# Cross-attention in a one-core decoder layer: score blocks 20 ahead, shifts added from PSUM two blocks ahead, four residual buffers

**Profile.** One profiled execution on the slowest core, in us unless ns is written; L12 is line 12 of the kernel. 1 busy time (PEld: TensorE's weight loads), 2 busy tenths in 40 slices (PEclk: granted clock), 3 DMA queues, 4 the chain that ended last, 5 costly groups with the idle time before them and its releaser, 6 DMA issues.

```text
span 1221.0 us, 17222 instructions
## 1 busy us (share of the span) xinstructions
PE 1162.9 (95%) x6432; PEld 941.3 (77%) x6432; DVE 862.7 (71%) x1292; ACT 551.7 (45%) x866; POOL 519.3 (43%) x443
## 2 busy tenths in 40 slices
PE   6999999999989999999999988887999999999998
PEld 5877777777767888888888866666888887888886
DVE  6676684784675658775767886663799887788875
ACT  5454454454353455553554433442443444444431
POOL 1256764754754112223225445331545752444431
PEclk9999999999989999999999998899999999999999
DMA  8010010101125343333253321301611111511101
GB/s 292 2 39 32 19 53 36 44 36 70 34 105 190 104 178 107 101 125 119 81 178 114 129 86 59 102 30 48 211 52 53 52 52 44 181 53 52 52 18 70
DMA packets 53570, 103.88 MB, mean 85 GB/s; under 512 B 4848, under 2 KB 17136, under 8 KB 52464
## 3 DMA queue, kind: packets, MB, share of 16 engines
q1 hardware_dynamic: 53488, 102.78, 25.4%
HBM read 85.99 MB, written 16.78 MB: 84 GB/s over the span
## 4 chain that ended last, share of the span: by engine, by line
PE 78%; DVE 10%; ACT 4%; POOL 4%; issue 3%; DMA 1%; SPq 0%; ACTq 0%; DVEq 0%; POOLq 0%
PE work L190 15%; PE work L192 14%; PE work L191 14%; PE score L190 4%; PE score L192 4%; PE score L191 4%; PE score L2530 4%; PE score L2532 4%; PE score L2531 4%; PE score L1157 2%; PE work L2530 2%; PE work L2532 2%; PE work L2531 2%; PE score L1171 1%; DVE fxt L2357 1%
## 5 line engine op out<-in xcount | busy, mean ns | idle before, releaser
L1510 POOL TENSOR_TENSOR x_acc<-x_acc,x_pr 128x512 f32<-128x512 f32 x56 | 84.2, 1503 | 190.5 <-ACT x_pr L1579 190.5
L2205 POOL TENSOR_TENSOR hid<-fg,hid 128x512 fp32r<-128x512 f32 x48 | 84.4, 1778 | 108.4 <-ACT hid L2272 108.4
L509 POOL TENSOR_TENSOR probs<-probs,band 128x544 f32<-128x544 f32 (+1 forms) x64 | 89.9, 1406 | 87.7 <-ACT probs L640 87.4
L190 PE MATMUL score<-pt_h,cn_h 128*128 128x512 f32 x256 | 103.8, 406 | 9.0 <-DVE pt_l L1691 8.8
L1691 DVE TENSOR_TENSOR pt_l<-x_pr,pt_h 128x512 fp32r<-128x512 f32 x64 | 82.4, 1287 | 41.8 <-ACT pt_h L1583 41.8
L192 PE MATMUL score<-pt_h,cn_l 128*128 128x512 f32 x256 | 101.7, 397 | 0.0
L191 PE MATMUL score<-pt_l,cn_h 128*128 128x512 f32 x256 | 101.6, 397 | 0.0
L190 PE MATMUL work<-x_q_h,ct_h 128*128 128x512 f32 x256 | 100.4, 392 | 0.0
L191 PE MATMUL work<-x_q_l,ct_h 128*128 128x512 f32 x256 | 99.8, 390 | 0.0
L192 PE MATMUL work<-x_q_h,ct_l 128*128 128x512 f32 x256 | 99.7, 389 | 0.0
L2530 PE MATMUL score<-fxt,w_hl 128*128 128x512 f32 x236 | 93.6, 397 | 5.9 <-ACT m L2256 5.0
(11 more groups left out here) (255 smaller groups left out, 3113.3 us busy)
## 6 DMA issues: line engine op xcount, KB each, us to landing
ct_raw<-in_ctx_t SPq DMA_DIRECT2D x32, 512.0 KB, 4.7
cn_raw<-in_ctx_n SPq DMA_DIRECT2D x32, 512.0 KB, 3.9
w_stage<-in_wg_t SPq DMA_DIRECT2D x12, 512.0 KB, 4.0
w_stage<-in_wu_t SPq DMA_DIRECT2D x12, 512.0 KB, 3.8
wd_raw<-in_wd_t SPq DMA_DIRECT2D x12, 512.0 KB, 3.7
x_in<-in_x SPq DMA_DIRECT2D x16, 256.0 KB, 2.8
xs<-in_x SPq DMA_DIRECT2D x4, 1024.0 KB, 5.3
x_scratch<-xs SPq DMA_DIRECT2D x4, 1024.0 KB, 4.7
```

The lines of the kernel that those rows point to most:

```text
L190: pe.matmul(out, hi_s, hi_m, start=first, stop=False)
L509: PL.tensor_tensor(probs[:, n % 2, :, 0:w], probs[:, n % 2, :, 0:w], band[:, c0:c0 + w].unsqueeze(1).to_broadcast([P, HPG, w]), ALU.mult). ...
L1510: nc.gpsimd.tensor_tensor(acc[:], acc[:], pr[:, j % 2, :], ALU.add).then_inc(acc_done, 1)
L2205: PL.tensor_tensor(hid[:, q, 1, :], g[:, q, :], hid[:, q, 0, :].bitcast(F32), ALU.subtract).then_inc(hidl_done, 1)
```

**Timings so far.**

| | us |
|---|---|
| median of 3 runs | 1227.72 |
| lowest, highest | 1224.91, 1228.27 |
| profiled execution | 1222.69 |
| its span | 1221.0 |
| TensorE matmul busy in the span | 1162.9 (95%) |
| VectorE busy | 862.7 (71%) |
| ScalarE busy | 551.7 (45%) |
| GpSimd busy | 519.3 (43%) |
| mean granted TensorE clock | 0.982 |

**Reference program.**

```python
def _L0_xattn_ref(query_source, key_source, value_source, Wq, bq, Wk, bk, Wv, bv):
    q = query_source @ Wq + bq
    k = key_source @ Wk + bk
    v = value_source @ Wv + bv
    scores = jnp.einsum('bqd,bkd->bqk', q, k)
    attn = jax.nn.softmax(scores, axis=-1)
    return jnp.einsum('bqk,bkd->bqd', attn, v)
...
x = x + _L0_attn_ref(_layernorm(x), ...)
x = x + _L0_xattn_ref(_layernorm(x), ctx_1024, ctx_1024, ...)
x = x + _L0_ffn_ref(_layernorm(x), ...)     # silu(x Wg) * (x Wu), times Wd
```

**Change tried.** Scores run 20 blocks ahead of the weighted sums instead of 18; two more blocks are made ahead of the loop. ScalarE no longer copies the spread shift into SBUF: VectorE adds it straight from PSUM, in one of the banks 2 and 3 by the group's parity, and does so for block j + 2 in iteration j, after the maxima. Maxima, shift and spread are made at blocks 12 to 14 of a group, not 14 and 15. The memory of the two shift tiles becomes two more residual buffers; all four rows of a group are loaded from block 12 on, and GpSimd adds the bias from block 13 on. The third group's projections go to blocks 2, 4, 6 and 9 of the last group instead of 1 to 4. Feed-forward statistics, norms, token differences, weight pieces and transposes are placed anew.

```diff
@@ -50,10 +50,10 @@
 LATE = (7, 15)
 NCHAIN = 11
 NR = 4
-LEAD = 18
+LEAD = 20
 SRING = 20
 FIRST = 12
-TURN_AT = {NS * CK - CK + 4: 0, NS * CK - CK + 6: 1, NS * CK - CK + 9: 2, NS * CK - CK + 12: 3, NS * CK - CK + 13: 4}
+TURN_AT = {NS * CK - CK + 3: 0, NS * CK - CK + 5: 1, NS * CK - CK + 8: 2, NS * CK - CK + 11: 3, NS * CK - CK + 13: 4}
 NTURN = len(TURN_AT)
 
 
@@ -125,8 +125,7 @@
     yield from (("c", 4), ("c", 5), ("c", 6), ("o", s, 0), ("o", s, 1), ("c", 7), ("o", s, 2), ("y", s, 0), ("c", 8),
                 ("o", s, 3), ("y", s, 1), ("c", 9), ("y", s, 2), ("c", 10), ("c", 11), ("y", s, 3))
     yield from (("c", j) for j in range(12, CK))
-    yield from (("z", s, 0), ("mt",), ("z", s, 1), ("mb",), ("z", s, 2), ("z", s, 3))
-    yield from (("c", j) for j in range(CK, LEAD))
+    yield from (("z", s, 0), ("mt",), ("z", s, 1), ("z", s, 2), ("z", s, 3))
 
 
 class Ring:
@@ -135,9 +134,9 @@
     def __init__(self, sem, work):
         self.work, self.order = work, list(ring_uses())
         self.nth = {key: n for n, key in enumerate(self.order)}
-        self.filled, self.act_freed, self.dve_freed, self.sc_copied, self.m_done, self.mb_copied = (
-            sem(n) for n in ("filled", "act_freed", "dve_freed", "sc_copied", "m_done", "mb_copied"))
-        kind = {"v": self.act_freed, "z": self.act_freed, "c": self.sc_copied, "mt": self.m_done, "mb": self.mb_copied}
+        self.filled, self.act_freed, self.dve_freed, self.sc_copied, self.m_done = (
+            sem(n) for n in ("filled", "act_freed", "dve_freed", "sc_copied", "m_done"))
+        kind = {"v": self.act_freed, "z": self.act_freed, "c": self.sc_copied, "mt": self.m_done}
         self.freed_by = [kind.get(key[0], self.dve_freed) for key in self.order]
         self.taken = []
 
...
@@ -731,10 +730,6 @@
                         if n == 14:
                             out_hi(group(s, 2))
                     if s == NS - 1:
-                        if n == FIRST - 2:
-                            wait_filled(act, ("v", s, 1, ST - 1))
-                            cross.act_query(act, 0, 0)
-                            cross.act_query(act, 0, 1)
                         if n in (FIRST - 1, FIRST, FIRST + 2):
                             cross.act_ct(act, (n - FIRST + 2) // 2 if n >= FIRST else 0)
                         for j in context_parts(s, n):
@@ -745,6 +740,10 @@
                         norm1(s + 1, n - 3)
                     if n in (7, 8, 9, 10) and s:
                         norm2(s - 1, n - 7)
+                    if s == NS - 1 and n == FIRST - 2:
+                        wait_filled(act, ("v", s, 1, ST - 1))
+                        cross.act_query(act, 0, 0)
+                        cross.act_query(act, 0, 1)
                     if n == 7:
                         exp(s, 8)
                         heads_hi(s, 3)
@@ -789,12 +788,14 @@
             query(s, 0)
             cross.act_ct(act, 9)
             query(s, 1)
-            cross.act_shift(act, 0)
             query(s, 2)
             query(s, 3)
-            cross.act_probs(act, 0)
             cross.act_scores(act, 16)
             cross.act_scores(act, 17)
+            cross.act_ct(act, 10)
+            cross.act_probs(act, 0)
+            cross.act_scores(act, 18)
+            cross.act_scores(act, 19)
             cross.act(act)
 
         @block.vector
@@ -1010,9 +1011,8 @@
                             turned("y", s - 1, t, x2t_h, x2t_l, y_hi)
                             constant(s - 1, t)
                     if s == NS - 1:
-                        if n == FIRST - 2:
-                            cross.dve_query(dve, 0, 0)
-                            cross.dve_query(dve, 0, 1)
+                        if FIRST - 2 <= n < FIRST:
+                            cross.dve_query(dve, 0, n - FIRST + 2)
                         if n in (FIRST - 1, FIRST, FIRST + 2):
                             cross.dve_ct(dve, (n - FIRST + 2) // 2 if n >= FIRST else 0)
                         for j in context_parts(s, n):
@@ -1064,8 +1064,12 @@
             cross.dve_shift(dve, 0)
             cross.dve_ct(dve, 9)
             cross.dve_sub(dve, 0)
+            cross.dve_sub(dve, 1)
+            cross.dve_maxima(dve, 17)
+            cross.dve_ct(dve, 10)
             cross.dve_probs(dve, 0)
-            cross.dve_maxima(dve, 17)
+            cross.dve_maxima(dve, 18)
+            cross.dve_maxima(dve, 19)
             cross.dve(dve)
 
         @block.tensor
@@ -1287,10 +1291,11 @@
             project_query(s, 0)
             cross.pe_maxima(pe, 0)
             project_query(s, 1)
-            cross.pe_shift(pe, 0)
             project_query(s, 2)
             project_query(s, 3)
-            for j in range(CK, LEAD):
+            cross.pe_scores(pe, CK)
+            cross.pe_shift(pe, 0)
+            for j in range(CK + 1, LEAD):
                 cross.pe_scores(pe, j)
             cross.pe(pe)
 
...
@@ -1333,8 +1338,8 @@
     pt_l = put("pt_l", 112640, [P, 2, SEQ], F32R)
     pr = put("x_pr", 116736, [P, 2, SEQ])
     acc = put("x_acc", 121344, [P, SEQ])
-    xr = [put("xr0", 123392, [P, D]), put("xr1", 209408, [P, D])]
-    shifts = [put("x_shifts0", 125440, [P, SEQ]), put("x_shifts1", 152064, [P, SEQ])]
+    xr = [put(f"xr{i}", offset, [P, D]) for i, offset in enumerate((123392, 209408, 125440, 152064))]
+    NXR = len(xr)
     spread = put("x_spread", 154112, [P, ST, P])
     wv_h = put("wv_h", 160256, [P, DK, D], F32R)
     wv_l = put("wv_l", 168448, [P, DK, D], F32R)
...
@@ -1385,10 +1389,10 @@
     oth_done = sem("oth_done")
     otl_done = sem("otl_done")
     y_ready = sem("y_ready")
-    xr_landed = [sem(f"xr_landed{i}") for i in range(2)]
+    xr_landed = [sem(f"xr_landed{i}") for i in range(NXR)]
     xb_done = sem("xbv_done")
     x2_done = sem("x2_done")
-    x2_stored = [sem(f"x2_stored{i}") for i in range(2)]
+    x2_stored = [sem(f"x2_stored{i}") for i in range(NXR)]
 
     cn_v = ctx_n.rearrange("b (t p) d -> b p t d", p=P)
     wv_v = wv.rearrange("(k p) n -> p k n", p=P)
@@ -1399,7 +1403,11 @@
         return s_first[:, n, :] if n < CK else s_more[:, n - CK, :]
 
     def s_bank(j):
-        return ring.bank(("c", j)) if j < LEAD else work[:, j % 2, :]
+        return ring.bank(("c", j)) if j < CK else work[:, j % 2, :]
+
+    def shift_bank(g):
+
+        return 3 - g % 2
 
     def cn_slot(m):
 
@@ -1409,7 +1417,10 @@
     CT_AT = {2 * n - LEAD - 2: n for n in range(LEAD // 2 + 1, NPIECES)}
     Q_AT = {CK * g - LEAD + 2 * h - 6: (g, h) for g in range(2, NS) for h in range(2)}
     WV_AT = {3: 0, 5: 1}
-    RESULT_AT = {CK * (g + 1) + 1 + t: ST * g + t for g in range(NS - 1) for t in range(ST)}
+    WEIGHTS_AT = {CK * (NS - 1) + 6: 0, CK * (NS - 1) + 7: 1, CK * (NS - 1) + 10: 2}
+    RESULT_AT = {CK * (g + 1) + 1 + t: ST * g + t for g in range(NS - 2) for t in range(ST)}
+    RESULT_AT.update({CK * (NS - 1) + i: ST * (NS - 2) + t for t, i in enumerate((2, 4, 6, 9))})
+    RESIDUAL_AT = {CK * (g + 1) - 3 + t: ST * g + t for g in range(NS) for t in range(ST) if g < NS - 1 or t < 3}
 
     def accs(j):
 
@@ -1437,13 +1448,13 @@
         sp.dma_start(cn_raw[:, m % 2], cn_v[b][:, 2 * p:2 * p + 2, :]).then_inc(cn_landed[m % 2], 16)
 
     def load_xr(sp, n):
-        if n >= 2:
-            sp.wait_ge(x2_stored[n % 2], 16 * (n // 2))
-        sp.dma_start(xr[n % 2][:], x1_dram[P * n:P * n + P, :]).then_inc(xr_landed[n % 2], 16)
+        if n >= NXR:
+            sp.wait_ge(x2_stored[n % NXR], 16 * (n // NXR))
+        sp.dma_start(xr[n % NXR][:], x1_dram[P * n:P * n + P, :]).then_inc(xr_landed[n % NXR], 16)
 
     def store_x2(sp, n):
         sp.wait_ge(x2_done, n + 1)
-        sp.dma_start(x2_dram[P * n:P * n + P, :], xr[n % 2][:]).then_inc(x2_stored[n % 2], 16)
+        sp.dma_start(x2_dram[P * n:P * n + P, :], xr[n % NXR][:]).then_inc(x2_stored[n % NXR], 16)
 
     def sync_program(sp):
         sp.wait_ge(cb_done, NS)
@@ -1456,43 +1467,37 @@
                 load_ct(sp, (j + LEAD) // 2 + 2)
             if j in (2, CK + 2):
                 load_q(sp, j // CK + 2)
-            if j % CK == CK - 4 and j < NSL - 4:
-                for n in range(2):
-                    load_xr(sp, j // CK * ST + n)
+            if j % CK == CK - 4:
+                for t in range(ST):
+                    load_xr(sp, j // CK * ST + t)
             if j - 1 in RESULT_AT:
-                n = RESULT_AT[j - 1]
-                store_x2(sp, n)
-                if n % ST < 2:
-                    load_xr(sp, n + 2)
+                store_x2(sp, RESULT_AT[j - 1])
             if j == 28:
                 sp.wait_ge(q_lo, 2 * NS)
                 ffn.sync_weights(sp, (0, 1))
+            if j == 42:
+                ffn.sync_weights(sp, (2,))
             if j == 2 * CK:
                 sp.wait_ge(sc_ready, 3 * CK)
-                for i in range(2):
-                    sp.wait_ge(x2_stored[i], 16 * ST // 2)
+                for i in range(NXR):
+                    sp.wait_ge(x2_stored[i], 16)
```

(161 more changed lines are left out.)

**Forecast.** TensorE was taken to bound the first and middle part, with other engines not keeping up in the tail. Waits of 21.8 us plus 5 us of clock, less 2 us for collisions, gave -25 us: 1203 us, range 1190 to 1217 us.

**Outcome.** New time over old: 0.9772, so faster.

The changed kernel takes 1198.55 us (median of 4 runs, 1197.35 to 1199.97) against 1226.53 us for the kernel before (4 runs). The ratio is 0.9772, with a 95% interval from 0.9751 to 0.9793: 28 us faster. Of all executions behind the times in this document one is left out: it took 4582.56 us, where the nine others of its kernel, the one with the subtraction one block ahead in ScalarE's new order, took 1225.51 to 1228.20 us.

What follows compares the result with a forecast made beforehand.

Steps and rivals of the forecast that it cites:

- The middle can bring nothing: First and middle part of the cross-attention, 340 us from 380 us: TensorE never idles at full clock, so no gain there.
- The residual waits: Tail and behind the loop: four buffers, earlier loads and spread projections remove waits of 6.6 us (projection banks) and 5.0 us (ScalarE).
- The spread's 5.8 us as a term of its own: Tail: earlier maxima and a shift bank ready two blocks ahead remove TensorE's 5.8 us wait on the third shift's spread.
- Half of the pt_l wait, 4.4 us: Tail: of 8.8 us waiting on pt_l, 4.4 us go, as the subtraction leaves the chain from shift to weights.
- 2 us for a collision on GpSimd: Set against the gain: 2 us lost because residuals and token sums now fall on the same GpSimd blocks.
- 5 us from the clock: Tail, 20 and 55 us stretches: fewer pauses win back half of the clock's 10 us shortfall, 5 us.
- The way to the other side: VectorE's last-placed PSUM subtraction and full score ring lose 0.7 us in each of 44 blocks: 31 us, 1234 us; slower 0.06.

**Why the prediction was right, and which of its steps were not.**

The forecast was 1203 us, 25 us less, against 1198.55 us measured, 28 us less. Direction and size hold. That the sum came so close is partly luck: one step was wrong, another term had the wrong sign, and the errors offset each other, as said below.

**The main cause.** The gain comes where TensorE has few matmuls left per block, in the last 20 blocks of the loop and the round behind them: it waits less there, and so works less at the low clock. The largest part is the residual part (four buffers instead of two, all rows loaded early, and the third group's projections spread over blocks 50 to 57). With it alone put back, the kernel took 0.9921 of the time before instead of 0.9772. Beside a kernel timed together with it, which differed from the changed one only in the blocks of four bias additions, it was 13 us slower (1213.39 against 1200.45 us). In the traces, the stretch from the first scores copied to the last addition of the feed-forward part was 12.8 us longer than in the changed kernel (847.4 against 834.6 us). The next is the place of the feed-forward work: at its old blocks the ratio was 0.9835 and that stretch 4.6 us longer. With the shift added one block ahead, in the old order of ScalarE's queue, the ratio was 0.9825, but the stretch only 0.6 us longer. By the ratios alone these three are 18, 8 and 6 us. The changed kernel was not timed beside them, though, and kernels with the same code up to there copied their first scores at 357.5 to 361.5 us, so the 6 us are not shown to belong to the part.

The parts do not add up. The subtraction two blocks ahead, with ScalarE's exponential ahead of its casts, gave 8 us by the ratios (1.0011 to 0.9946) and 9.7 us in that stretch when it was added to a kernel with only the longer lead and the early shift, and taken out of the changed kernel, with the old order, it cost 0.6 us there. Of the 24.8 us by which the stretch of the changed kernel is shorter than that of the kernel with lead and early shift, the three parts undone one at a time explain 12.8 + 4.6 + 0.6 = 18.0 us. The rest stays open: the addition straight from PSUM, without ScalarE's copy, was never undone alone. Nor were the buffers and the spreading separated. The traces only say where the 12.8 us lie: 5.7 us in the round behind the loop, where the wait for late rows came back, and 6.8 us in the last 20 blocks, where TensorE waited 2.8 us for the reciprocal at the third group's first projection.

**The middle can bring nothing: right.** From 380 to 720 us TensorE was busy for 340.00 us before and 338.98 us after, and the 344 us behind the first feed-forward round are the same to 0.1 us.

**The residual waits: right for one, half right for the other.** The forecast took away 6.6 us of waits for results and 5.0 us for ScalarE behind the loop, both as consequences of late residual rows. They fell to 2.1 and 0.6 us. With two buffers the wait behind the loop was back at 6.4 us, and the chain led through a store of 2.01 us, a load of 2.56 us, the same again for the fourth row, the bias additions and the weight sums queued behind them on GpSimd. The round behind the loop took 59.0 us before, 57.4 us with two buffers and 50.0 to 51.7 us in the changed kernel and its variants with four. The wait for results stayed at 2.1 us even with two buffers, where 2.8 us for the reciprocal took its place. In the kernel before, the 4.5 us of it that went were not a late load: the bias addition started at 748.87 us, behind the block's sum in GpSimd's queue (747.61 us), and that sum waited for the exponential (746.90 us).

**The spread's 5.8 us as a term of its own: this step was wrong.** The wait did vanish, but it is not worth 5.8 us where it is taken away. The longer lead and the earlier shift alone, in the kernel before, gave 1.0011 of its time, 0.3% better than the longer lead without the early shift (1.0040); the 5.8 us had turned into a wait of 6.0 us for VectorE's remainders of the outputs and a longer wait for the weights' remainder pt_l (12.6 us instead of 11.2). VectorE had three pieces of feed-forward weights at the same blocks, one of them 2.80 us and the subtraction behind it 2.77 us. By the code, what the early shift does is make the subtraction two blocks ahead possible, since block 48's is done in iteration 46, and the lead of 20 lets the maxima be complete by then; the gain of 0.65% came with that subtraction and the exponential ahead of the casts.

**Half of the pt_l wait, 4.4 us: this term had the wrong sign.** TensorE's wait for the remainder of the weights rose from 8.8 to 9.5 us, where 4.4 us were to go. The forecast counted only the chain from subtraction to remainder, and left out that the remainder itself can be stretched: in the changed kernel GpSimd works without a pause from 724.6 to 748.2 us, and VectorE's pt_l takes up to 2.07 us there against 0.68 us at the median. From its timeline:

```profile
733.74 2.37 POOL L2161 TENSOR_TENSOR tn<-fxn,tn 128x1024 f32<-128x1024 f32 x1
...
734.59 2.07 DVE L1683 TENSOR_TENSOR pt_l<-x_pr,pt_h 128x512 fp32r<-128x512 f32 x1 [1.35 <-ACT pt_h L1581]
736.08 1.73 POOL L1519 TENSOR_TENSOR xr<-xr,bv_row 128x512 f32<-128x512 f32 x1
...
736.59 0.68 DVE L1679 TENSOR_TENSOR x_s<-work,x_s 128x512 f32<-128x512 f32 x1
```

The remainder ends 0.55 us after GpSimd's instruction (736.66 against 736.11 us), and the addition of the shift, which has one operand in PSUM, runs beside the next one without delay. In the chain that ended last, the pieces from 724.55 us on are GpSimd's sums, bias additions and token differences, and they lead to a remainder and to TensorE, whose matmuls then follow each other at 0.43 us until 746.4 us (start, us, what):

```profile
737.81 0.35 POOL fxn L2163
...
741.25 1.76 DVE pt_l L1683
...
743.06 0.80 PE score L189
```

**2 us for a collision on GpSimd: the place was right, the cost not shown.** Residual additions and token differences do fall on the same blocks. But with the four additions moved four blocks later, the kernel was not faster (ratio 0.9809, 0.9786 to 0.9832, against 0.9751 to 0.9793), and the wait on pt_l was 11.2 us. In that run a remainder took 2.82 us beside a token difference. The token differences were not moved too, so how much of the remaining pt_l wait comes from GpSimd's work as a whole is open.

**5 us from the clock: too little.** In the two stretches that the forecast looked at, 20 and 55 us long, the shortfall fell from its 10 us to 20 x 0.09 + 55 x 0.03 = 3.5 us, by 6.5 us. Over the whole span the same matmuls took 7.5 us less of busy time. In the stretch from 740 to 795 us the granted clock rose from 0.88 to 0.97; such a mean mixes the two levels, 1.2 and 2.4 GHz, and the low one followed upon pauses: in the kernel with two buffers, after the wait of 6.4 us, the matmuls followed each other at 0.43 us until 846.9 us and at 0.23 us from there.

**Why the sum still came out.** The forecast took 21.8 us of waits away where 14.0 us went, counted 5 us of clock where 7.5 us came, and set 2 us against it that no run shows: 24.8 us, where the traces differ by 22.8 us (14.0 of these waits, 1.3 of other pauses, 7.5 of clock). The other 5 us of the 28 us are not in the traces: the profiled execution of before was 4 us faster than its median, and that of the changed kernel 1.4 us slower than its own. The closeness of 25 and 28 us is luck to that extent.

**The way to the other side: it did not come, but a loss of that size is near.** The feared loss was a VectorE that holds up each of 44 blocks by 0.7 us, with the subtraction last and from PSUM. With the subtraction last and two ahead it doesn't, and from PSUM it takes 0.68 us at the median, as from SBUF. But with the subtraction one ahead and ScalarE's context casts behind its exponential, the steps close to a ring of 5.6 us per block, the part up to the last scores lost 14.6 us, the last 20 blocks 11.9 us, and the kernel took 1.0014 of the time before: the whole gain. With the context casts put back ahead of the exponential, the same subtraction one block ahead took 0.9825. So the position of one subtraction is worth 2.4% in the new order of ScalarE's queue; in the old order, two ahead was not run.

**What to carry to other kernels.**

A wait that the profile names is worth its length only if nothing else stands right behind it in the same engine's queue: look at what the waiting engine would do next and who is still late for it, before taking the row as a term. Where TensorE had little work per step left, buffers that let loads start early, with the projections spread over more steps, brought 13 us here, more than the early shift, which brought little by itself. Moving one step of a chain ahead and reordering the queue around it belong together; undone one at a time they can show a loss as large as the whole gain, so an undo test should restore the order that went with the part. And a small difference between two whole times is best looked for stage by stage: of the 0.5%, 6 us, between two kernels here, only 0.6 us lay in the part that differed.

**What the hardware showed.**

A VectorE tensor_tensor with both operands in SBUF waits for the elementwise instruction that GpSimd is working on, and one with an operand in PSUM does not. The remainder `pt_l` took 0.68 us at best and up to 2.85 us. Of its 64 instructions 53 took over 0.8 us in the kernel before and 16 in the changed one. Every one of these 69 started while an instruction of GpSimd ran, and ended 0.54 to 0.56 us after that instruction, however long it was: it is held until GpSimd is done, not slowed in proportion. Its median was 1.40 us in the kernel before, where GpSimd's sum of the same block ran beside it, and 0.68 us in the changed one, where the context cast and its remainder came in between. One remainder, at 705.18 us in the changed kernel, ran beside GpSimd's root of 128x4 elements and took 0.68 us all the same.

The addition of the shift from SBUF took up to 2.09 us before, and from PSUM never more than 0.69 us after, though 7 of the 64 additions lay within an instruction of GpSimd. It is not its new place in the queue: in the kernel that made it two blocks ahead but from SBUF, it took up to 1.75 us.

```profile
L1687 DVE TENSOR_TENSOR x_s<-x_s,x_shifts x52: 674/681/2093, 434.5 to 812.9; 128x512 f32<-128x512 f32 x52
```

```profile
L1679 DVE TENSOR_TENSOR x_s<-work,x_s x52: 675/682/694, 443.0 to 797.5; 128x512 f32<-128x512 f32 x52
```

The Trainium skill, page "SBUF — State Buffer", section "SBUF: two separate sides", says that VectorE and GpSimd hold a shared pair of ports exclusively for a whole instruction, VectorE in a two-port mode or with two SBUF inputs (the latter only against a GpSimd instruction that reads SBUF), and that the one that comes second blocks. These rows agree: of the two forms only that with two SBUF inputs is held up, and each time it ends only 0.54 to 0.56 us after GpSimd's instruction. Reading PSUM cost nothing at the median (681 and 682 ns).
